# Five squares of each twelve pairs on VectorE, spectral products by source block, and convolution taps before the mixing split

## The edit

- Stage 3: in the pairs 1, 3, 5, 7 and 9 of each batch, VectorE squares the second unit instead of ScalarE: it copies the scores from PSUM to a new buffer d2 and squares from there in two halves. TensorE may write the PSUM bank anew after the copy. The mask of the pair before comes behind these squares.
- Stage 4: the mixes go by source block, both parities of a block in turn. The first products wait only for the units of their source block, five mixes come ahead of the first product, and the other mixes are placed among the products at set steps. Each accumulator takes its three products (low x high, high x low, high x high) in a row.
- Stage 4: GpSimd makes the difference of the lag table instead of VectorE.
- Stage 2: VectorE's scaling and splitting of the mixing tensors comes after the taps instead of before them.

```diff
@@ -285,6 +285,7 @@
...
         g2 = l2("g2", [P, 4, 2, HALF])
+        d2 = l2("d2", [P, 2, HALF])
         relp = l2("relp", [P, 2 * N - P])
@@ -463,6 +464,14 @@
...
+        def by_dve(u):
+            return u % (2 * NP2) in (3, 7, 11, 15, 19)
+        def by_act(u):
+            return sum(not by_dve(v) for v in range(u + 1))
         def masked2(u):
@@ -487,19 +496,22 @@
...
         NI = NB // 2
-        MIXES = NB * KC // KF
-        SUMS = ((0, ((0, 0), (1, 1), (2, 2), (3, 3))), (1, ((0, 1), (2, 3))), (2, ((4, 4),)), (4, ((1, 2),)), (3, ((0, 3),)))
+        SUMS = ((0, ((0, 0), (1, 1), (3, 3))), (1, ((0, 1), (4, 2))), (2, ((0, 2), (1, 3))), (NI, ((2, 4),)), (3, ((0, 3),)))
+        STEPS = [(src, part, dst, q, n) for src, d in SUMS for part, dst in d for q in range(2) for n in range(3)]
+        UNITS = (0, 1, 2, 3, 4, NB, 5, NB + 1, 6, 7)
+        NU = len(UNITS)
+        NEED = {src: max(UNITS.index(m) for m in ((NB, NB + 1) if src == NI else (2 * src, 2 * src + 1))) + 1 for src in range(NI + 1)}
+        MIXSTEP = {0: [(0, 5, 18), (0, 6, 24), (0, 7, 36), (1, 0, 42), (1, 1, 48)], 1: [(1, m, 9 * (m - 2)) for m in range(2, NB)]}
+        for k in range(2, KF - KF // KC):
+            MIXSTEP[k] = [(k // 2 + 1, NB // 2 * (k % 2) + j, 12 * j) for j in range(NB // 2)]
         accs = [pp[0][:, 0:HALF], pp[0][:, HALF:N], pp[1][:, 0:HALF], pp[1][:, HALF:N], pp[2][:, 0:HALF]]
...
-            return 2 * PARTS * kc + m + 1 + (m % NI == NI - 1) + (m >= NI)
-        def sums(kc, par):
-            return 2 * PARTS * kc + PARTS * par + NI
+            return NU * kc + UNITS.index(m) + 1
@@ -612,6 +624,10 @@
...
             nc.gpsimd.memset(v2p[:, :, :, :], 0.0).then_inc(S("l2_zero"), 1)
+            for k in range(KF):
+                pool.wait_ge(S(f"ld_tz{k % TZ}"), 32 * (k // TZ + 1))
+                nc.gpsimd.tensor_tensor(lags(k, 3, 1, 2), lags(k, 3, -2, 2), lags(k, 2, 0, 2), ALU.subtract).then_inc(S("st_dif"), 1)
@@ -831,8 +847,10 @@
...
                     pe.wait_ge(S("l2_vb"), 1)
-                if u >= 2:
-                    pe.wait_ge(S("l2_sq"), u - 1)
+                if u >= 2 and by_dve(u - 2):
+                    pe.wait_ge(S("l2_dve"), 2 * (u - 1 - by_act(u - 2)) - 1)
+                elif u >= 2:
+                    pe.wait_ge(S("l2_sq"), by_act(u - 2))
                 lo = (NB - 1 - m) * P
@@ -937,9 +955,9 @@
...
                 q = kc * NB + m
-                par, blk = divmod(m, NI)
-                if q in (0, NI // 2):
-                    pe.wait_ge(S("xst"), stacked(2, 1, 2 * q // NI))
+                blk, par = divmod(m, 2)
+                if q in (0, NB // 2):
+                    pe.wait_ge(S("xst"), stacked(2, 1, 2 * q // NB))
                 if q >= len(ring3):
@@ -950,25 +968,26 @@
...
                 i.then_inc(S("st_mix"), 1)
-            for m in range(NB):
+            for m in range(5):
                 mix(0, m)
+            opened = set()
             for k in range(KF):
                 kc, kk = divmod(k, KF // KC)
-                if kk == 0:
-                    pe.wait_ge(S("st_wl"), 2 * PARTS * (kc + 1))
                 pe.wait_ge(S("st_tzl"), k + 1)
...
                 w_hi, w_lo = [w[kc % 2][:, :, :, kk, :].rearrange("p (r i b) q e -> p r i b q e", r=2, i=PARTS) for w in (wbh, wbl)]
-                for q in range(2):
-                    for g, (part, pairs) in enumerate(SUMS):
-                        if kc + 1 < KC and g + PARTS * q < 2 * MIXES and (g + PARTS * q) % 2 == 0:
-                            mix(kc + 1, kk * MIXES + (g + PARTS * q) // 2)
-                        for n, (t, w) in enumerate(((tl, w_hi), (th, w_lo), (th, w_hi))):
-                            for src, dst in pairs:
-                                i = mm(accs[dst][:, q * P:q * P + 2 * P], t[:, q, part * P:part * P + P], w[:, :, src, :, q, :],
-                                       start=(k == 0 and q == 0 and n == 0 and part in (0, 2)), stop=(k == KF - 1 and q == 1 and n == 2),
-                                       skip_group_check=True)
+                last = None
+                for x, (src, part, dst, q, n) in enumerate(STEPS):
+                    for c, m, at in MIXSTEP.get(k, ()):
+                        if at == x:
+                            mix(c, m)
+                    if kk == 0 and src != last:
+                        pe.wait_ge(S("st_wl"), NU * kc + NEED[src])
+                    last = src
+                    t, w = ((tl, w_hi), (th, w_lo), (th, w_hi))[n]
+                    i = mm(accs[dst][:, q * P:q * P + 2 * P], t[:, q, part * P:part * P + P], w[:, :, src, :, q, :],
+                           start=dst not in opened, stop=(k == KF - 1 and q == 1 and n == 2), skip_group_check=True)
+                    opened.add(dst)
                 i.then_inc(S("st_conv"), 1)
@@ -1288,6 +1307,8 @@
...
                 for u in (2 * w, 2 * w + 1):
+                    if by_dve(u):
+                        continue
                     b, hp, m, a, z = U2[u]
@@ -1296,7 +1317,9 @@
...
                         l2_silu(STEP2[w - 1])
-                act.wait_ge(S("l2_sq"), 2 * w + 2)
+                act.wait_ge(S("l2_sq"), by_act(2 * w + 1))
+                if by_dve(2 * w + 1):
+                    act.wait_ge(S("l2_dve"), 2 * (2 * w + 2 - by_act(2 * w + 1)))
                 A_(pair2(g2, w), pair2(g2, w), ACT.Silu).then_inc(S("l2_gate"), 1)
@@ -1337,30 +1360,30 @@
...
             def mixed_hi(kc, m):
+                w = wbh[kc % 2].rearrange("p (u b) a k e -> p u (b a k e)", b=B)
                 q = kc * NB + m
-                par, blk = divmod(m, NI)
-                w = wbh[kc % 2].rearrange("p (u b) a k e -> p u (b a k e)", b=B)
+                blk, par = divmod(m, 2)
                 act.wait_ge(S("st_mix"), q + 1)
...
                     if kc:
-                        act.wait_ge(S("st_wl"), sums(kc - 1, par))
+                        act.wait_ge(S("st_wl"), units(kc - 1, NB + par))
                     A_(both[:, par, :], ring3[q % len(ring3)], ACT.Copy)
                 A_(w[:, PARTS * par + blk, :], ring3[q % len(ring3)], ACT.Copy).then_inc(S("st_wh"), 1)
-                if blk == 2:
+                if m in (4, 5):
+                    par = m - 4
                     act.wait_ge(S("st_sum"), 2 * kc + par + 1)
...
             for k in range(KF):
-                kc, kk = divmod(k, KF // KC)
                 if k + 1 < KF:
                     table_hi(k + 1)
-                if kc + 1 < KC:
-                    for m in range(kk * MIXES, (kk + 1) * MIXES):
-                        mixed_hi(kc + 1, m)
+                for c, m, _ in MIXSTEP.get(k, ()):
+                    if c:
+                        mixed_hi(c, m)
             act.wait_ge(S("st_conv"), KF)
@@ -1642,19 +1665,6 @@
...
             link(nv.tensor_tensor(mraw[:, 2, 0:n], mraw[:, 0, 0:n], mraw[:, 0, n:2 * n], ALU.subtract))
-            dve.wait_ge(S("mix_sig"), 2)
-            for q in range(2):
...
-            last.then_inc(S("mix_split"), 1)
@@ -1682,6 +1692,19 @@
...
             last.then_inc(S("l1_taps"), 1)
+            dve.wait_ge(S("mix_sig"), 2)
+            for q in range(2):
+                m = mraw[:, 1 + q, 0:n].rearrange("p (k e) -> p k e", e=C)
+                last = nv.tensor_tensor(m, m, bc(G(32, 32 + KF), 2, C), ALU.mult)
+            last.then_inc(S("mix_pq"), 1)
+            dve.wait_ge(S("mix_hi"), 2)
+            for q in range(2):
+                nv.tensor_tensor(ml[:, :, q, :, :], mraw[:, 1 + q, 0:n].rearrange("p (a k e) -> p a k e", a=KC, k=KF // KC),
+                                 mh[:, :, q, :, :].bitcast(F32), ALU.subtract)
+            for b in range(B):
+                last = nv.tensor_tensor(arl[:, :, b, C * b:C * b + C], mraw[:, 0, 2 * n:].rearrange("p (g e) -> p g e", e=C),
+                                        arh[:, :, b, C * b:C * b + C].bitcast(F32), ALU.subtract)
+            last.then_inc(S("mix_split"), 1)
             for a, c in enumerate(HALVES):
@@ -1764,16 +1787,31 @@
...
                 nv.scalar_tensor_tensor(out=ac2[b][:, c], in0=sq2[b][:, c], scalar=V("lnb"), in1=a2[b][:, c], op0=ALU.add, op1=ALU.mult).then_inc(S("l2_au"), 1)
-            for u in range(len(U2)):
-                if diagonal2(u) and u % 2:
-                    w = u // 2
-                    dve.wait_ge(S("l2_gate"), w + 1)
-                    t = pair2(g2, w)[:, :, :, 0:P]
-                    nv.tensor_tensor(t, t, bc(bc(K("causal"), 1, 2), 1, 2), ALU.mult).then_inc(S("l2_mask"), 1)
-                if u % 2 and u // 2 - 1 in STEP2:
-                    l2_stack(STEP2[u // 2 - 1])
-                if u == 2 * NP2 + 11:
+            def l2_mask(w):
+                dve.wait_ge(S("l2_gate"), w + 1)
+                t = pair2(g2, w)[:, :, :, 0:P]
+                nv.tensor_tensor(t, t, bc(bc(K("causal"), 1, 2), 1, 2), ALU.mult).then_inc(S("l2_mask"), 1)
+            for w in range(B * NP2):
+                u = 2 * w + 1
+                if by_dve(u):
```

(36 more changed lines are left out.)

## The program it belongs to

```python
# stage 2: convolution whose taps come from the input
att = softmax(sigmoid(x.mean(axis=(2, 3)) @ ksm_w.T), axis=1)
agg = einsum('bk,koihwc->boihwc', att, dft_weight)
kernels = clip(ifft2(agg[..., 0] + 1j * agg[..., 1], norm='ortho').real, -10, 10)
out = (conv3x3(x, kernels) + bias) * fbm_scale

# stage 3: the second attention (4 heads of 16), causal
scores = einsum('bhnd,bhmd->bhnm', qh, kh) / sqrt(hd)
scores = where(causal, scores * scores, 0)
self_attn = einsum('bhnm,bhmd->bhnd', silu(scores), vh)
pos_attn = einsum('nm,bmd->bnd', rel, v)
a = layernorm(concat([self_attn, pos_attn])) * gamma + beta
out = relu(u * a @ Wf + bf) + x

# stage 4: spectral mixing, 16 filters phi, two parities
out = einsum('btkd,k,kde->bte', U_plus, s, Mpp) + einsum('btkd,k,kde->bte', U_minus, s, Mpm)
# U_plus = causal convolution of u with phi; U_minus = the same with alternating signs;
# to it comes an autoregressive term of three lags
```

## The kernel as it stood

| | before |
|---|---|
| median of 3 runs | 700.59 us (694.04 to 701.20) |
| the profiled execution | 694.86 us, span 693.0 us |
| TensorE busy | 569.4 us (82%) |
| VectorE busy | 408.0 us (59%) |
| ScalarE busy | 365.2 us (53%) |
| GpSimd busy | 61.6 us (9%) |

### Its profile

One profiled execution on the slowest core, in us unless ns is written; L12 is line 12 of the kernel. 1 busy time (PEld: TensorE's weight loads), 2 busy tenths in 40 slices (PEclk: granted clock), 3 DMA queues, 4 the chain that ended last, 5 costly groups with the idle time before them and its releaser, 6 DMA issues.

```text
span 693.0 us, 9055 instructions
## 1 busy us (share of the span) xinstructions
PE 569.4 (82%) x3548; PEld 372.7 (54%) x3548; DVE 408.0 (59%) x708; ACT 365.2 (53%) x528; POOL 61.6 (9%) x80
## 2 busy tenths in 40 slices
PE   2899996382986989999599999999685999994664
PEld 1655544260473444446599999999562433331431
DVE  5566878795356332125866777660556786763526
ACT  4565434101146999862645555540285775772374
POOL 1930604500200000000000000000000000000000
PEclk9999998595858999996599999999698999997676
DMA  8030423600310000000002222210000000000000
GB/s 310 7 139 1 170 104 120 283 1 0 104 45 0 1 0 1 1 0 1 0 33 68 68 69 70 63 31 1 1 0 0 1 1 1 0 1 4 0 0 30
DMA packets 9981, 30.02 MB, mean 43 GB/s; under 512 B 1744, under 2 KB 2512, under 8 KB 9680
## 3 DMA queue, kind: packets, MB, share of 16 engines
q1 hardware_dynamic: 8928, 28.11, 11.6%
q10 hardware_dynamic: 1008, 1.30, 0.6%
HBM read 28.88 MB, written 0.52 MB: 42 GB/s over the span
## 4 chain that ended last, share of the span: by engine, by line
PE 64%; DVE 23%; ACT 8%; issue 5%; DMA 1%; DVEq 0%; ACTq 0%
PE pp L969 15%; PE pp L1039 5%; PE pp L1066 4%; PE pp L855 3%; PE pp L838 2%; PE pp L950 2%; PE pp L689 2%; DVE q L1887 2%; PE pp L714 2%; PE pp L951 2%; PE pp L848 2%; PE pp L668 2%; PE pp L1051 2%; PE pp L624 2%; PE pp L625 1%
## 5 line engine op out<-in xcount | busy, mean ns | idle before, releaser
L1399 ACT ACTIVATE p<-pp 128x1024 f32<-128x1024 f32 x64 | 62.1, 1022 | 30.6 <-PE pp L1039 30.6
L969 PE MATMUL pp<-wbl,tzh 128*128 128x256 f32 x288 | 61.0, 285 | 0.0
L969 PE MATMUL pp<-wbh,tzl 128*128 128x256 f32 x288 | 60.9, 284 | 0.0
L969 PE MATMUL pp<-wbh,tzh 128*128 128x256 f32 x288 | 60.7, 284 | 0.0
L1350 ACT ACTIVATE wbh<-pp 128x512 fp32r<-128x512 f32 x64 | 37.8, 596 | 36.4 <-PE pp L951 36.4
L1820 DVE TENSOR_TENSOR wbl<-pp,wbh 128x512 fp32r<-128x512 f32 x64 | 42.6, 686 | 14.5 <-ACT wbh L1350 14.5
L1039 PE MATMUL pp<-q,k 128*128 128x512 f32 x128 | 42.2, 445 | 6.9 <-DVE k L1887 6.7
L969 PEld LDWEIGHTS pp<-wbh,tzh 128*128 128x128 f32 x288 | 46.3, 193 | 0.0
L969 PEld LDWEIGHTS pp<-wbh,tzl 128*128 128x128 f32 x288 | 46.3, 193 | 0.0
L969 PEld LDWEIGHTS pp<-wbl,tzh 128*128 128x128 f32 x288 | 46.3, 193 | 0.0
L624 PE MATMUL pp<-xst,wl 128*128 128x512 f32 x68 | 35.4, 520 | 10.5 <-DVE one L1856 4.3
(11 more groups left out here) (334 smaller groups left out, 1206.6 us busy)
## 6 DMA issues: line engine op xcount, KB each, us to landing
spec<-in_spec SPq DMA_DIRECT2D x16, 576.0 KB, 4.8
mraw<-in_mix SPq DMA_DIRECT2D x1, 4480.0 KB, 13.2
tz<-in_phi SPq DMA_DIRECT2D x16, 256.5 KB, 3.7
tz<-in_phi SPq DMA_DIRECT2D x16, 256.0 KB, 3.2
wraw<-in_proj SPq DMA_DIRECT2D x1, 1312.0 KB, 13.9
cst<-in_cst SPq DMA_DIRECT2D x1, 971.5 KB, 11.2
relp<-in_posw SPq DMA_DIRECT2D x1, 960.0 KB, 4.2
mask<-in_mask ACTq DMA_DIRECT2D x1, 736.0 KB, 9.5
```

The source lines that it names most:

```text
L969: i = mm(accs[dst][:, q * P:q * P + 2 * P], t[:, q, part * P:part * P + P], w[:, :, src, :, q, :], start=(k == 0 and q == 0 and n == 0 and ...
L1399: A_(p3[p % P3][:, :], ring[p % 2][:, :], ACT.Exp).then_inc(S("l3_exp"), 1)
```

## Forecast, written ahead of the run

Three stretches, each with its own limit (waits for VectorE's taps, mixes before the first product, TensorE in attention), add up: about 7.7 + 6.5 + 2.5 = 17 us off 695 to 701, giving 682 us, range 673 to 691.

## On the chip

Slower: a run takes 1.6% more time than it did.

The changed kernel takes 709.79 us (median of 4 runs, 708.81 to 711.07) against 699.50 us of the kernel before beside it (median of 4): 1.0162 times, with an interval from 1.0102 to 1.0222. It is slower by 1.6%, 10 to 11 us.

The account below looks back on a forecast made before the run.

Parts of the forecast that it names:

- taps: Stage 2: with the taps first they start as soon as the aggregation ends; 7.7 us off the path, gain 7 to 8.
- spectral stage: Stage 4: products start after five mixes instead of eight and two sums; net gain 5 to 8 us, say 6.5.
- attention: Stage 3, second attention: squares move from ScalarE to VectorE, TensorE takes over as limit; gain 2 to 3 us.
- ten squares of 1 us: Second attention: ten squares of about 1 us leave ScalarE; 2 to 3 us of the 10 counted as gain.
- falling clock: Attention and spectral product stream: new pauses lower TensorE's clock; part of the slower case, about 708 us.
- the way to a slower kernel: Masks behind VectorE's copies and squares hold value products, and TensorE's clock falls; about 708 us, chance of slower 0.03.
- VectorE had room: Second attention: VectorE is busy only 11 to 13 of 40 us, though masks queue behind its squares.
- TensorE is the limit late in the loop: Second attention, second half: TensorE already limits, busy 38.53 us from 280 to 320 us against ScalarE's 25.31.
- 6 + 2: Spectral stage start: about 6 us from needing only five mixes, about 2 us from GpSimd making the difference earlier.

## Review

### Why the prediction was wrong

It forecast 682 us as the sum of three gains: taps 7 to 8 us, spectral stage 5 to 8 us, attention 2 to 3 us. The kernel took 709.79 us. Two of the three were sized well; the third, the attention, had the wrong sign.

**The main cause: in ten of the 16 pairs with a causal mask, the mask comes behind VectorE's copy and squares of the next pair.** TensorE works in order and has the value product of that masked pair ahead of the next scores; so for nine of these ten pairs it stands still, 20.7 us in all (0.9 before), and ScalarE then waits for the scores (29.0 us, 8.8 before). The attention loop grew from 94.0 to 120.8 us. A kernel with the same late masks, where ScalarE did every square and VectorE's three operations went into a buffer that nobody reads, had a loop of 118.0 us and took 708.65 us (one run). With all squares on ScalarE and the masks at once, the rest of the change unaltered, the loop was 91.3 us and the whole 682.19 us. So the delay of the masks by itself costs 26.7 us, or 24.0 us against the loop of the kernel before. And with the masks put ahead of VectorE's copy and squares, and nothing else moved, the loop of the changed kernel fell from 120.8 to 100.1 us.

**The order of TensorE's work makes it so dear.** A mask lasts 0.69 us. In the cycle that was followed, it began 4.6 us after its SiLU had ended, TensorE stood 2.55 us for it, and the cycle of two pairs grew from 6.98 to 10.59 us. There is one pair of lookahead: scores of a pair, then the value product of the pair before. What holds the value product holds the next scores, and with them ScalarE and the next SiLU; nothing of the next pair is left to fill the gap. The Trainium skill, in "PSUM — Partial Sum Buffer", section "Engine vs sequencer instructions", says that matmuls start and complete in program order; the trace agrees, with the next scores 0.93 us after the held value product began (229.96 and 229.03 us).

**Part of the loss is clock.** In the loop the granted clock, a mean over stretches at 2.4 and at 1.2 GHz, fell from 0.95 to 0.89 of the former, and the same 399 matmuls took 93.96 us of busy time instead of 85.36: 8.6 of the 26.8 us. The other 18.2 us are idle time. In the kernel with masks at once and all squares on ScalarE the clock was 0.98, and with late masks and all squares on ScalarE 0.89. It did not go by the idle time alone: with the masks ahead of VectorE's squares TensorE stood idle 15.4 us of the loop at 0.95, the clock of the kernel before with 8.6 us idle. So that the pauses lowered the clock is likely, but no run tried it apart.

**VectorE's squares are no gain even with the masks in time.** With the mask moved ahead of the copy and squares the loop was 100.1 us and the kernel 690.70 us: still 8.8 us longer than the loop with all squares on ScalarE, and 6.1 us longer than before. With the mask between the copy and the squares the kernel took 693.08 us. The prediction counted ten squares of 1 us taken from ScalarE and 2 to 3 us of them as gain. But SiLU needs both squares, and VectorE's came later than ScalarE's own would have: SiLU waited 17.2 us for them, 1.7 us at each of ten pairs, more than the 1.02 us that the square takes on ScalarE. The copy of 1.22 us and the two squares of 1.29 us start only once the scores are there and, in that order, once the mask is done. The two costs do not add up (26.7 + 8.8 is more than the 29.5 us between 120.8 and 91.3): they overlap in part.

**The step that failed.** The failed step is the attention's term of the sum, 2 to 3 us gained, where 26.9 us were lost: the wait for the masks stood in it at nothing. The prediction saw that the masks would queue behind the squares and that they would hold the value products, and named this, with a falling clock, as the way to a slower kernel, at about 708 us, close to what came. (The falling clock that it also expected among the spectral products did not come: in their first 17.4 us it was 0.92 in both kernels, and behind that 1.00.) But it gave a slower kernel 3 chances in 100, and in the sum it set the attention by busy time: VectorE had room (11 to 13 of 40 us), so its new work seemed free. Its reading that TensorE is the limit late in the loop holds (busy 23.61 of the last 23.9 us, before), though the stretch that it went by, 280 to 320 us, runs 16 us past the loop's end. Room on an engine says how much fits, not when the single result comes that others wait for. Walking one cycle with the new order would have shown it: scores, 1.22 and 1.29 us of VectorE, 0.69 us for the mask, and only then the value product.

**The taps: as forecast.** From the first aggregation matmul to the first of the convolution it took 25.43 us instead of 33.16. The 7.7 us are what the trace before had shown as VectorE's detour through the mixing tensors, and the changed kernel and the four variants of it that were run all show the same 25.4 us. About 0.7 us of it was gone again when the attention began; on that way lies a wait for VectorE, 1.5 us longer, that the prediction did not have (last section).

**The spectral stage: as forecast, 6.5 us said and 5.7 measured.** From the first mix to the first spectral product the time fell from 13.74 to 5.56 us, 8.2 us less, and by 8.2 to 8.4 us in the changed kernel and its four variants; the prediction had said 6 + 2. The products with the mixes among them then took 133.7 instead of 131.2 us. Counted from the last value product the first product comes 9.2 us sooner (from 325.11 to 357.56 us, before from 303.37 to 345.01), but 1.0 us of that lies ahead of the first mix, in work that the change leaves alone; that stretch was 26.9 to 29.7 us long in these five kernels and 27.9 before. Taps and spectral stage together, without the squares on VectorE, made the kernel 13 us faster.

The spans add up: 1.9 us later at the start of stage 2 (137.15 against 135.29, ahead of anything changed), -7.7 for the taps, +0.7 up to the attention, +26.9 in it (first score to the start of the last value product), -9.2 and +2.5 in the spectral stage, +1.3 behind it; unrounded 16.3 us, the difference of the two spans (709.3 - 693.0). The medians lie only 10.3 us apart: the profiled execution before was near the fast end of its runs (694.86 us), the changed one the slowest of its four (711.07 us), so single terms may be off by some us.

### What to carry to other kernels

Before work goes to an engine with room, look for the short operation on that engine that others wait for, and keep it ahead of the new work: here an operation of 0.69 us behind 2.5 us of new work cost 24 to 27 us over ten pairs. In a loop with one step of lookahead price a change by walking one cycle in program order, engine by engine, not by busy shares. And when several changes come together, price them apart: two of the three here were worth 13 us, which the third hid.

### What the runs showed of the hardware

VectorE was slower where it met GpSimd's lag differences, in the layer norm ahead of the attention. The timeline of the changed kernel there (start us, us, engine, line, operation): GpSimd's first three differences, the same VectorE operation beside them and after them, and the first projection matmul:

```profile
183.64 4.62 POOL L630 TENSOR_TENSOR tz<-tz 128x512 f32<-128x512 f32 x3 [3.19 <-DMA tz<-in_phi]
...
184.21 2.92 DVE L1537 TENSOR_TENSOR xst<-xn,xst 64x512 fp32r<-64x512 f32 x2 [0.77 <-ACT xst L1201]
...
187.28 0.39 PE L832 MATMUL pp<-wl,xst 128*128 128x64 f32 x1 [2.92 <-DVE xst L1537]
...
188.61 1.40 DVE L1537 TENSOR_TENSOR xst<-xn,xst 64x512 fp32r<-64x512 f32 x2 [0.76 <-ACT xst L1201]
```

Two subtractions took 2.92 us beside GpSimd and 1.40 us without it, and the time fell on the path: the first projection of the attention waited 2.92 us for them, and 1.40 us before. In the other kernels with this change the pair took 3.05 to 3.46 us. The Trainium skill, in "SBUF — State Buffer", section "Who interferes with whom", says that a VectorE instruction with two SBUF inputs contends with a GpSimd instruction that reads SBUF; these subtractions have two such inputs, and the trace agrees. That GpSimd's reads were the cause was not tried apart.
